# Two one-column activations and a new call order in the stacks of local attention

### Which function is being tuned?

```python
def layer(x):                                  # x: 256 tokens x 128 channels
    h = shift_tokens(x)                        # upper 64 channels come from the token before
    q, k, v = jnp.split(h @ Wqkv, 3, -1)       # heads of 64 channels
    q, k = l2norm(q) * q_scale, l2norm(k) * k_scale
    q, k = rotary_xpos(q, k)
    p = softmax(8 * q @ k.T + mask)            # own window and the one before it
    x = x + (p @ v) @ Wo
    h = layer_norm(shift_tokens(x)) * g + b
    a, gate = jnp.split(h @ W1 + b1, 2, -1)    # 341 columns each
    return x + (a * gelu(gate)) @ W2 + b2
```

### What was edited?

Two tiles of one column are added. `ready_exp` runs one Exp on a column after the copy of the turned output of unit 1, and `ready_gelu` runs one Gelu on a column ahead of `copy_fhT`; both write a tile that nothing reads. All four engine programs get a new order of calls. The start of the loop body is set at another place, so that many calls move from `i + 1` to `i` or from `i` to `i - 1` without moving in the stream. Everything that the functions themselves compute, wait for and signal stays as it was.

```diff
@@ -296,6 +296,7 @@
 
         norm = NormStream(nc, ctx, before, x, z, None, ident, psum)
         idle = sb("idle", [P, 1])
+        ready = [sb("ready_gelu", [P, 1]), sb("ready_exp", [P, 1])]
         table = sb("table", [P, 2, NT, 4, HD])
         maskb = sb("maskb", [P, 2, 512], BF16)
 
@@ -485,27 +486,27 @@
                         .then_inc(frs_ready.sem, 1)
 
                 for i in range(-1, N + 1):
+                    turn_half(i, 0, "q")
+                    turn_half(i, 0, "k")
+                    norms(i, 0, "q")
+                    norms(i, 0, "k")
+                    turn_half(i, 1, "q")
+                    summed_k(i, 0)
+                    norms(i, 1, "q")
+                    turn_half(i, 1, "k")
+                    turn_half(i, 2, "q")
+                    summed_k(i, 1)
+                    deviation(i - 1)
+                    norms(i, 1, "k")
+                    norms(i, 2, "q")
+                    turn_half(i, 2, "k")
+                    norms(i, 2, "k")
+                    summed_k(i, 2)
+                    turn_half(i, 3, "q")
+                    norms(i, 3, "q")
+                    norms(i, 3, "k")
                     turn_half(i, 3, "k")
                     summed_k(i, 3)
-                    turn_half(i + 1, 0, "q")
-                    turn_half(i + 1, 0, "k")
-                    norms(i + 1, 0, "q")
-                    summed_k(i + 1, 0)
-                    norms(i + 1, 0, "k")
-                    norms(i + 1, 1, "q")
-                    turn_half(i + 1, 1, "q")
-                    norms(i + 1, 1, "k")
-                    turn_half(i + 1, 1, "k")
-                    turn_half(i + 1, 2, "q")
-                    summed_k(i + 1, 1)
-                    deviation(i)
-                    norms(i + 1, 2, "q")
-                    norms(i + 1, 2, "k")
-                    turn_half(i + 1, 2, "k")
-                    turn_half(i + 1, 3, "q")
-                    summed_k(i + 1, 2)
-                    norms(i + 1, 3, "q")
-                    norms(i + 1, 3, "k")
             @block.vector
             def _(dve):
                 dve.wait_ge(cleared, own.CLEARED)
@@ -680,74 +681,74 @@
 
                 dve.wait_ge(mask_ready, 1)
                 for i in range(-1, N + 1):
-                    squares(i, 2, "q")
+                    straight(i, 0, "k")
+                    summed_q(i, 0)
+                    squares(i, 1, "q")
+                    scaled(i, 0, "q")
+                    reciprocals(i - 1, 3, 0)
+                    reciprocals(i - 1, 3, 1)
+                    floor(i, 1, "q")
+                    divided(i - 1, 3, 0)
+                    divided(i - 1, 3, 1)
+                    add_attention(i - 1, 0)
+                    scaled(i, 0, "k")
+                    straight(i, 1, "q")
+                    straight(i, 1, "k")
                     summed_q(i, 1)
                     add_attention(i - 1, 1)
+                    scaled(i, 1, "q")
+                    squares(i, 1, "k")
+                    feed_norm(i - 1)
+                    squares(i, 2, "q")
+                    floor(i, 1, "k")
+                    squares(i, 2, "k")
                     floor(i, 2, "q")
-                    feed_norm(i - 1)
-                    squares(i, 2, "k")
-                    scaled(i, 1, "q")
+                    straight(i, 2, "q")
+                    feed_scale(i - 1)
+                    floor(i, 2, "k")
                     scaled(i, 1, "k")
-                    feed_scale(i - 1)
-                    straight(i, 2, "q")
-                    floor(i, 2, "k")
+                    straight(i, 2, "k")
                     summed_q(i, 2)
+                    row_max(i, 0)
                     squares(i, 3, "q")
+                    subtract(i, 0)
                     scaled(i, 2, "q")
-                    straight(i, 2, "k")
+                    floor(i, 3, "q")
+                    straight(i, 3, "q")
+                    feed_hidden(i - 1)
                     squares(i, 3, "k")
-                    row_max(i, 0)
-                    floor(i, 3, "q")
-                    subtract(i, 0)
-                    feed_hidden(i - 1)
                     row_max(i, 1)
+                    floor(i, 3, "k")
                     subtract(i, 1)
                     scaled(i, 2, "k")
-                    floor(i, 3, "k")
-                    straight(i, 3, "q")
                     summed_q(i, 3)
                     scaled(i, 3, "q")
+                    straight(i, 3, "k")
                     reciprocals(i, 0, 0)
+                    divided(i, 0, 0)
                     reciprocals(i, 0, 1)
-                    straight(i, 3, "k")
                     add_feed(i - 1)
-                    divided(i, 0, 0)
                     divided(i, 0, 1)
                     scaled(i, 3, "k")
+                    row_max(i, 2)
+                    reciprocals(i, 1, 0)
+                    subtract(i, 2)
                     if (i + 1) % SEQ == 0 and i + 1 >= SEQ and has(i + 1):
                         tables((i + 1) // SEQ)
-                    row_max(i, 2)
-                    reciprocals(i, 1, 0)
                     reciprocals(i, 1, 1)
-                    subtract(i, 2)
                     divided(i, 1, 0)
                     divided(i, 1, 1)
+                    row_max(i, 3)
+                    subtract(i, 3)
+                    squares(i + 1, 0, "q")
+                    reciprocals(i, 2, 0)
+                    floor(i + 1, 0, "q")
+                    divided(i, 2, 0)
+                    reciprocals(i, 2, 1)
+                    squares(i + 1, 0, "k")
+                    divided(i, 2, 1)
+                    floor(i + 1, 0, "k")
                     straight(i + 1, 0, "q")
-                    squares(i + 1, 0, "q")
-                    row_max(i, 3)
-                    floor(i + 1, 0, "q")
-                    subtract(i, 3)
-                    squares(i + 1, 0, "k")
-                    floor(i + 1, 0, "k")
-                    summed_q(i + 1, 0)
-                    straight(i + 1, 0, "k")
-                    reciprocals(i, 2, 0)
-                    reciprocals(i, 2, 1)
-                    divided(i, 2, 0)
-                    divided(i, 2, 1)
-                    squares(i + 1, 1, "q")
-                    squares(i + 1, 1, "k")
-                    scaled(i + 1, 0, "q")
-                    reciprocals(i, 3, 0)
-                    floor(i + 1, 1, "q")
-                    reciprocals(i, 3, 1)
-                    divided(i, 3, 0)
-                    straight(i + 1, 1, "q")
-                    divided(i, 3, 1)
-                    floor(i + 1, 1, "k")
-                    add_attention(i, 0)
-                    scaled(i + 1, 0, "k")
-                    straight(i + 1, 1, "k")
             @block.scalar
             def _(act):
                 choose_tables(act, ident, idle, ACT.Exp)
@@ -861,6 +862,16 @@
                     act.activation(fhT[:], psum[B_T][:, 0:TOK], ACT.Identity, bias=gb[:, s, 1:2], scale=gb[:, s, 0:1])\
                        .then_inc(fhT_moved.sem, 1)
 
+                def ready_gelu(f):
+                    if not has(f):
+                        return
+                    choose_tables(act, ident, ready[0], ACT.Gelu)
+
+                def ready_exp(f):
+                    if not has(f):
+                        return
+                    choose_tables(act, ident, ready[1], ACT.Exp)
+
                 def gates(f):
                     if not has(f):
                         return
@@ -873,6 +884,35 @@
                                        bias=b1[0:n, s, HCH + c:HCH + c + 1]).then_inc(gl_ready.sem, 1)
 
                 for i in range(-1, N + 1):
+                    copy_pT(i - 1, 2)
+                    exponentials(i - 1, 3)
+                    square(i, 0, "k")
+                    copy_pT(i - 1, 3)
+                    copy_chunk(i, 0, "v")
+                    copy_chunk(i, 1, "q")
+                    copy_oT(i - 1, 1)
+                    ready_exp(i - 1)
+                    square(i, 1, "q")
+                    copy_oT(i - 1, 2)
+                    copy_chunk(i, 1, "k")
+                    square(i, 1, "k")
+                    copy_oT(i - 1, 3)
+                    copy_chunk(i, 1, "v")
+                    copy_chunk(i, 2, "q")
+                    copy_qk(i, 0, "q")
+                    square(i, 2, "q")
+                    copy_chunk(i, 2, "k")
+                    copy_shifted(i - 1)
+                    square(i, 2, "k")
+                    copy_chunk(i, 2, "v")
+                    copy_qk(i, 0, "k")
+                    copy_chunk(i, 3, "q")
+                    square(i, 3, "q")
+                    copy_chunk(i, 3, "k")
+                    copy_qk(i, 1, "q")
+                    ready_gelu(i - 1)
+                    copy_fhT(i - 1)
+                    square(i, 3, "k")
                     copy_chunk(i, 3, "v")
                     copy_qk(i, 1, "k")
                     gates(i - 1)
```

(61 more changed lines are left out.)

### Where does the old version spend its time?

How to read it: one execution, slowest core, us unless ns; L and a number is a source line. 1 busy time by engine, 2 the same in 40 slices (tenths; PEclk the granted TensorE clock), 3 DMA queues, 4 the chain that set the end, 5 groups by cost and what they waited for, 6 DMA issues and landing times. The chain is left out here.

```text
span 1019.8 us, 24909 instructions; the slowest of 8 cores (999.4 to 1019.8 us)
## 1 busy us (share of the span) xinstructions
PE 871.8 (85%) x7471; PEld 602.2 (59%) x7471; DVE 659.3 (65%) x1606; ACT 530.4 (52%) x1041; POOL 503.4 (49%) x499
## 2 busy tenths in 40 slices
PE   4998579999999899998899986686769889878898
PEld 3776345666666666666566665454655556656576
DVE  4776377877888778787687872664546665633333
ACT  0244266876777768777587772331324565533221
POOL 6000397787787877877678770203125632601000
PEclk9999699999999999999999999897868787878899
DMA  8100032135225325225312230610502110100000
GB/s 264 44 8 11 5 79 43 38 79 144 44 43 144 80 43 145 58 43 125 84 38 59 42 61 2 192 59 0 184 1 37 26 33 17 29 10 1 1 1 11
DMA packets 139203, 59.30 MB, mean 58 GB/s; under 512 B 122913, under 2 KB 135714, under 8 KB 137922
## 3 DMA queue, kind: packets, MB, share of 16 engines
q1 hardware_dynamic: 139074, 57.71, 23.6%
HBM read 29.90 MB, written 0.52 MB: 30 GB/s over the span
## 5 line engine op out<-in xcount | busy, mean ns | idle before, releaser
L462 POOL TENSOR_TENSOR lo_t<-lo_qc,lo_table 128x256 f32<-128x256 f32 x192 | 149.5, 804 | 60.9 <-ACT lo_qc L784 52.0
L445 POOL TENSOR_TENSOR lo_rn<-lo_ssq,lo_power 128x8 f32<-128x8 f32 x96 | 170.3, 1778 | 17.1 <-DVE lo_ssq L545 16.6
L950 PE MATMUL bank<-lo_wqkv,lo_hT 128*128 128x512 f32 x288 | 144.0, 603 | 6.2 <-ACT lo_sq L792 3.8
L558 DVE TENSOR_TENSOR lo_t<-lo_qc,lo_table 128x512 f32<-128x512 f32 x96 | 76.0, 792 | 12.4 <-ACT lo_qc L784 9.4
L118 POOL MEMSET n_power<- 128x2 f32 x8 | 0.8, 101 | 166.8 <-POOLq L1253 86.3
L967 PE MATMUL bank<-ident_sb,lo_qr 128*128 128x128 f32 x384 | 61.0, 282 | 16.7 <-DVE lo_hu L663 10.7
L579 DVE TENSOR_TENSOR lo_qr<-lo_t,lo_rn 128x512 f32<-128x512 f32 x96 | 65.2, 688 | 14.3 <-POOL lo_t L474 13.1
L967 PEld LDWEIGHTS bank<-ident_sb,lo_qr 128*128 128x128 f32 x384 | 42.0, 142 | 53.6 <-issue 53.6
L474 POOL TENSOR_TENSOR lo_t<-lo_t 128x512 f32<-128x512 f32 x48 | 61.1, 1273 | 17.3 <-DVE lo_t L558 17.0
L65 PE MATMUL bank<-ident_sb 128*128 128x128 f32 x334 | 55.0, 335 | 15.7 <-PEq L2794 9.0
L536 DVE TENSOR_REDUCE lo_ssq<-lo_sq 128x8 f32<-128x512 f32 x96 | 64.1, 678 | 4.9 <-ACT lo_sq L792 4.8
(11 more groups left out here) (345 smaller groups left out, 1970.4 us busy)
## 6 DMA issues: line engine op xcount, KB each, us to landing
lo_vw<-lo_vtok SPq DMA_DIRECT2D x180, 128.0 KB, 3.4
lo_wqkv<-in_lo_Wqkv_dram SPq DMA_DIRECT2D x6, 1536.0 KB, 9.2
rf_W<-in_rf_W_dram SPq DMA_DIRECT2D x2, 2048.0 KB, 13.2
lt_vw<-lt_vtok SPq DMA_DIRECT2D x28, 128.0 KB, 3.0
lo_wo<-in_lo_Wo_dram SPq DMA_DIRECT2D x6, 512.0 KB, 9.6
lo_w<-in_lo_W_dram SPq DMA_DIRECT2D x6, 341.0 KB, 6.5
lt_wqkv<-in_lt_Wqkv_dram SPq DMA_DIRECT2D x2, 768.0 KB, 7.8
lo_w<-in_lo_W_dram SPq DMA_DIRECT2D x6, 192.0 KB, 5.9
```

The lines of the kernel that those rows point to most:

```text
L445: pool.tensor_tensor(out=rn[:, n % 4, :], in0=ssq[:, n % 4, :], in1=power[:], op=ALU.pow)\
L462: last = pool.tensor_tensor(out=dst[:, :, o:o + 32], in0=src[:, :, s:s + 32], in1=table[:, i // SEQ % 2, u // 2, row, o:o + 32].unsqueeze( ...
L558: dve.tensor_tensor(out=fresh(t1[:, n % TB, :], HD), in0=fresh(qc[:, n % 4, :], HD), in1=table[:, i // SEQ % 2, t, row, :].unsqueeze(1).to ...
L950: pe.matmul(psum[bank][:], hT[:, i % 2, t * P:(t + 1) * P], wqkv[:, i // SEQ % 2, col:col + CW], start=True, stop=True).then_inc(qkv_ready ...
```

### How long did it take before?

| | |
|---|---|
| median of 3 runs | 1014.84 us (1013.97 to 1015.98) |
| profiled execution, its own time | 1021.63 us |
| its span, on the slowest core | 1019.8 us |
| spans of the 8 cores | 999.4 to 1019.8 us |
| TensorE matmul busy on that core | 871.8 us (85%) |
| VectorE busy | 659.3 us (65%) |
| ScalarE busy | 530.4 us (52%) |
| GpSimd busy | 503.4 us (49%) |
| feed activations of `lo` (Gelu), first and last start | 184.0 and 638.3 us |

### Did it help?

The edit saved 0.51% of the run time.

The changed kernel takes 1007.35 us (median of 22 runs, 1005.03 to 1022.29) against 1015.5 us for the kernel before (22 runs). The ratio is 0.9949, with a 95% interval of 0.9927 to 0.9972: 0.51% less, about 5 us. The ratio leaves out executions in which the cores of one die ran at a lower clock than the others, and so is smaller than the gap of the two medians.

What follows compares the result with a forecast made beforehand. TensorE was taken to set the long stack's pace, busy 36.97 of 40 us, so little more than its idle time could be won. Terms of -8 - 1 + 3 gave about -6 us, or 1009 us, range 999 to 1019.

Steps and rivals of the forecast that it cites:

- the cover of the waits for the residual in the long stack: TensorE, long stack: projection chunks between output projections and the turning or shift cover 6.0 + 2.5 us; 8 us gained over twelve turns.
- The early Gelu load: ScalarE, long stack: load moved ahead of the feed input's copy delays that copy; Gelus start some 0.2 us earlier; gain 0 to 3 us.
- new waits behind ScalarE: Long stack: ScalarE gets its work later in the turn, so new waits behind it cost an estimated 3 us.
- The wait for turned probabilities: TensorE: this 7.0 us wait may shrink a little as q's third turning moves behind the probabilities' second, or come back elsewhere.
- the short stack: The stack of four turns: its time may move by 2 us either way.
- The Exp column: ScalarE: the added one-column Exp takes about 0.2 us without a load, as Exp is the loaded table there.

### Why was the prediction right, and where it was not?

**The size of the whole.** Forecast was 6 us less, 1009 us in a range of 999 to 1019; measured were 1007.35 us and 0.51%, about 5 us less. The sum came out better than its terms: new waits cost more than was put in for them, other waits gave back more, and the waits of the long stack that the trace lists add up to a gain of 2.7 us, not 6. That the total came within 1 us is in part luck.

**The main cause is the cover of the waits for the residual in the long stack.** The step said: TensorE sets the pace there, and projection chunks put between the output projections and what waits for their sum cover 8.5 us of waits. In the traces these waits fell from 6.0 + 2.8 us to 0.5 + 0.7 us on core 0, and the stack from 452.7 to 447.4 us on the mean of eight cores. With TensorE's calls there put back alone, the kernel took 1.0101 times the time of before, where the whole change takes 0.9949 times; the waits came back at 0.54 and 0.22 us a turn. That run lost 15 us rather than 9, since chunks put back in one program waited another 0.92 us a turn for ScalarE; put back in both programs, the long stack still took 463 us, since a square then waited for VectorE. So the waits show 8 to 9 us for the cover; no run took the cover away without opening others, and none had it alone in the old orders.

**The early Gelu load takes no wait off the path.** The step said: ScalarE has only 0.29 us of gap there, so a load ahead of the copy of the feed's turned input pushes everything behind it back, and little is won, 0 to 3 us. That held in the traces. With the columns removed from the new order the long stack took 447.9 against 447.4 us; with the columns alone added to the old order the kernel became 0.67% slower, as TensorE waited 1.46 us a turn for the copy instead of 0.97 us for the feed's product. In the time of the whole kernel the columns may be worth more in the new order, some 4 us, which is not settled (below). The Trainium skill, page "ScalarE: Activation LUTs", section "What ACT_TABLE_LOAD costs", gives about 1.28 us for a load and 1.38 us more for a drain. The trace agrees with the first figure and shows nothing of the second: a copy ends at 421.26 us, the load starts at 421.28 and the column at 422.57 us.

**A term that was mis-sized: new waits behind ScalarE.** They were put at 3 us. Measured were 6.9 us for the feed's turned input and 2.4 us for a copy of q on core 0, while the wait for the feed's product gave back only 1.6 us. The wait for turned probabilities gave back 3.3 us where 1 us was forecast. The listed waits of core 0 add up to 34.5 us before and 31.8 us after, 2.7 us less; all its idle time in that stretch fell from 40.6 to 35.5 us, and its long stack became 5.9 us shorter. The rest lies in gaps too small for a row.

**A term whose mechanism was missed: the short stack.** It was given 2 us either way for its four turns, and no way was named in which it could lose. The same move that covers waits in the long stack uncovers them here, as unit 1 has no q and k chunk to fill in: waits of 0.94, 0.26, 0.94 and 0.84 us stood within some 6 us, and on six of the eight cores of the profile the granted clock fell to 1.2 GHz behind them in each of the first two turns. Such a turn took 35.8 and then 34.5 us, against 33.2 and 33.0 us on a core with the same calls and no fall, and 33.8 and 33.4 us in the kernel before. So without the falls the new order would have won 0.6 and 0.4 us, and with them it lost 2.0 and 1.1 us on these cores. With two chunks put back on TensorE these falls were gone on all eight cores, and the turns took 33.0 and 32.6 us. The falls are not the whole of the stack's 101.6 us at a mean clock of 0.93: on core 0 most of the time at the lower clock lies near the stack's end, from 888 us on, where the kernel before has such a fall too on two of six cores. With the old orders in the short stack alone, the kernel took 0.9886 times the time of before, 0.63% or about 6 us less than the whole change; of this the profiles show 2.8 us from the first Gelu of the short stack to the end. The two chunks put back won nothing that the kernel's time could show (0.9942, 0.9896 to 0.9989, against 0.9949). The size of this term is therefore open, between the 3 us that the first two turns show and the 6 us of that run. The Trainium skill, page "TensorE: Matmul & The Clock Gate", section "A second HAM failure mode: psum-queue depth-cycling", tells of a bf16 kernel in which frequent short idles between groups of matmuls made the clock swing between its two levels. The rows here agree only in part: behind the same waits the clock fell in some turns and stayed up in others.

**The Exp column** was forecast at 0.2 us without a load; it takes 0.19 us and has none.

**The sum, stretch by stretch.** Without the two cores of the kernel before that ran the short stack at a clock of 0.81, the mean span fell from 1006.3 to 998.8 us: 3.2 us less up to the first Gelu, 5.2 us less in the long stack, 1.8 us less between the stacks, 1.8 us more in the short stack and 0.9 us more behind it. Only the 5.2 us are clear of scatter. Two other runs with the same calls up to the first Gelu reach it at 183.4 and 184.3 us, where the changed kernel does at 181.9; and the stretch between the stacks differs by up to 6.5 us from core to core of one run, as does its clock (0.84 to 0.90).

What stays open is what the columns are worth in the new order, where the run without them gave 0.999 (0.9965 to 1.0015) against 0.9949 (0.9927 to 0.9972), and what the new order costs in the short stack.

### What carries over to other kernels?

On the engine that sets the pace, put independent work between a result and the step that needs its sum: on core 0, 1.02 us of matmuls hid a wait of 0.55 us in ten of eleven turns. Check such an order in each shape of the code that shares it, as a call that is empty in one shape leaves the wait open. Before moving a table load off one wait, look for a gap as long as the load between the new place and the next result that others need; here the gap was 0.29 us for a load of 1.28 us, and in the old order the move cost 0.67%. And look at an order of several engines as a whole, since one program put back on its own lost more than the waits it returned.

### What did the hardware show that was not expected?

Waits of under 1 us each can stand in front of a fall of TensorE's clock. Behind four of them within some 6 us, 0.94, 0.26, 0.94 and 0.84 us, it fell on core 0 in the first turn of the short stack, and two matmuls of a projection took 1.91 us instead of 1.02. But the same waits do not always bring it: in the third turn on core 0, and in the first two on core 5, they passed at a clock of 1.00. The same holds for a single idle in the long stack of the kernel without the columns: behind one of 1.94 us on core 0 a turning took 1.09 us instead of 0.63, while one of 2.06 us five turns earlier passed without a fall. What a fall costs can be read from the length of the turns: the first took 35.8 us with one and 33.2 us without, the second 34.5 and 33.0 us.
